# GpSimd computes the norms' scale by a power, and ScalarE normalises every second tile

**Profile.** The page is one execution under the profiler, slowest core; times in us unless marked ns, Lnnn a source line. Parts: engine busy times, 40 slices in busy tenths (PEclk is TensorE's granted clock), DMA queues, the critical chain, the costliest instruction groups (busy, mean ns, idle before and its releaser), DMA issues. The chain is left out here.

```text
span 740.8 us, 13201 instructions
## 1 busy us (share of the span) xinstructions
PE 674.7 (91%) x4508; PEld 583.2 (79%) x4508; DVE 372.9 (50%) x905; ACT 275.6 (37%) x561; POOL 205.3 (28%) x208
## 2 busy tenths in 40 slices
PE   4998899999979999987889989999999879899997
PEld 2466879869959999965767788899998557778886
DVE  6764621343563344447777575353435567776111
ACT  4311421350234444253445533335341435454312
POOL 3832000120002443320644106445342216440000
PEclk9999989999999999999799999999999989999999
DMA  3602154150164554447876017588633588740542
GB/s 101 165 13 49 26 140 102 52 143 1 40 167 118 166 139 91 70 89 200 216 192 124 17 45 216 158 185 202 153 63 60 127 199 237 177 82 1 139 113 69
DMA packets 90218, 86.10 MB, mean 116 GB/s; under 512 B 21345, under 2 KB 78196, under 8 KB 90152
## 3 DMA queue, kind: packets, MB, share of 16 engines
q1 hardware_dynamic: 78632, 69.83, 36.8%
q0 software_dynamic: 10240, 14.64, 10.1%
q10 hardware_dynamic: 1296, 0.98, 0.5%
HBM read 60.95 MB, written 24.60 MB: 115 GB/s over the span
## 5 line engine op out<-in xcount | busy, mean ns | idle before, releaser
L2403 POOL DMA_INDIRECT sum_scratch<-area,f_row_index x48 | 74.8, 1559 | 163.2 <-DVE area L2326 137.9
L2077 PE MATMUL psum<-w,area 128*112 128x192 f32 (+1 forms) x576 | 96.2, 326 | 0.0
L2077 PEld LDWEIGHTS psum<-w,area 128*112 128x112 f32 (+1 forms) x576 | 93.5, 183 | 0.0
L288 PE MATMUL psum<-ident 128*128 128x128 f32 x624 | 81.8, 289 | 4.6 <-issue 1.4
L288 PEld LDWEIGHTS psum<-ident 128*128 128x128 f32 x624 | 77.8, 203 | 6.7 <-issue 5.3
L857 DVE TENSOR_REDUCE neg_max<-psum 128x4 f32<-128x1024 f32 x48 | 58.6, 1220 | 21.0 <-PE psum L757 20.7
L2184 DVE TENSOR_TENSOR q_parts<-w,q_parts 128x1536 fp32r<-128x1536 f32 x16 | 28.1, 1757 | 78.7 <-ACT q_parts L2114 78.7
L905 POOL TENSOR_TENSOR shift<-ident,neg_max 128x256 fp32r<-128x256 f32 x48 | 38.1, 794 | 69.4 <-DVE neg_max L857 61.1
L769 PE MATMUL psum<-q_parts,k_parts 128*128 128x256 f32 x192 | 54.2, 312 | 0.4
L757 PE MATMUL psum<-k_parts,q_parts 128*128 128x256 f32 x192 | 36.5, 316 | 17.9 <-DMA k_parts<-k_scratch 12.1
L770 PE MATMUL psum<-shift,ones_r 128*128 128x256 f32 x192 | 50.1, 291 | 0.0
(11 more groups left out here) (277 smaller groups left out, 1368.8 us busy)
## 6 DMA issues: line engine op xcount, KB each, us to landing
w<-in_f_w_dram SPq DMA_DIRECT2D x32, 576.0 KB, 4.4
w<-in_f_w_dram SPq DMA_DIRECT2D x16, 384.0 KB, 4.8
w<-in_f_w_dram SPq DMA_DIRECT2D x32, 192.0 KB, 5.4
q_parts<-q_scratch SPq DMA_DIRECT2D x32, 192.0 KB, 3.7
q_scratch<-area SPq DMA_DIRECT2D x18, 192.0 KB, 2.5
q_parts<-q_scratch SPq DMA_DIRECT2D x32, 96.0 KB, 3.1
k_parts<-k_scratch SPq DMA_DIRECT2D x42, 64.0 KB, 3.4
sorted_scratch<-zeros POOLq DMA_DIRECT2D x1, 2412.0 KB, 13.4
```

Of the source, the lines that this page charges most:

```text
L288: pe.matmul(net.psum[:, bank, 0:P], net.ident[:, :], net.ident[:, :], start=True, stop=True)
L2077: ins = pe.matmul(out, x.hidden[:, fc, R * c:R * (c + 1)], net.w2[:, b, fc, :], start=(fc == 0), stop=(fc == FCH - 1))
L2403: pool.indirect_dma_start(net.sum_dram[:, :], bass.IndirectOffsetOnAxis(ap=row_index[0:size, b, c:c + 1], axis=0), x.y[0:size, b, c, :], N ...
```

**Starting point.**

| | before |
|---|---|
| runs | 738.09, 741.63, 743.70 us; median 741.63 us |
| span of the profiled execution | 740.8 us |
| busy: TensorE, VectorE, ScalarE, GpSimd | 674.7, 372.9, 275.6, 205.3 us |
| statistics on VectorE (L332, L335) | 64 of 349 ns, 64 of 165 ns |
| deviation on ScalarE (L401) | 32 of 295 ns |
| table loads for it (L396) | 7 of 1283 ns |
| reciprocal on VectorE (L340) | 32 of 143 ns |
| normalising on VectorE (L343) | 64 of 377 ns |
| transposes on TensorE wait for the normalised tile | 12.5 us, 8 times |

**Computes.**

```python
def _ln_c(v, eps=1e-06):          # _ln_t is the same with eps=1e-05
    m = jnp.mean(v, axis=-1, keepdims=True)
    s = jnp.var(v, axis=-1, keepdims=True)
    return (v - m) / jnp.sqrt(s + eps)

x = x + _L0_conv_ref(_ln_c(x), ...)      # attention in small windows
t = _to_tokens(x)
t = t + _L0_ffn_ref(_ln_t(t), ...)       # one of 3 experts for each image
x = _from_tokens(t, x)
x = x + _L1_conv_ref(_ln_c(x), ...)      # Fourier mixer
t = t + _L1_ffn_ref(_ln_t(t), ...)       # 2 of 8 experts for each token
x = x + _L2_conv_ref(_ln_c(x), ...)      # attention
t = t + _L2_ffn_ref(_ln_t(t), ...)       # 2 of 8 experts for each token
x = x + _L3_conv_ref(_ln_c(x), ...)      # attention
t = t + _L3_ffn_ref(_ln_t(t), ...)       # one of 3 experts for each image
```

**Change tried.** GpSimd adds epsilon to the variances of a pair, raises the sum to the power of -0.5, and makes the negative mean times the scale. VectorE normalises the first tile of the pair with mean and scale; ScalarE normalises the second as scale times x plus the bias (minus mean times scale). The square root on ScalarE with its table load and the reciprocal on VectorE are gone. Who reads normalised tiles waits for both engines. In the Fourier mixer's block GpSimd's part of the norm ahead of it stands behind the zero fill and the two DMA issues, and ahead of the bias.

```diff
--- before.py
+++ after.py
@@ -107,6 +107,8 @@
         self.eps = sb("eps", [P, 2])
         self.table_in = sb("table_in", [P, 1])
         self.rstd = sb("rstd", [P, TILES])
+        self.less_mean = sb("less_mean", [P, TILES])
+        self.half = sb("half", [P, 2])
         self.v_tok = sb("v_tok", [P, TILES, D])
         self.neg_max = sb("neg_max", [P, HEADS, 2])
         self.inv_sum = sb("inv_sum", [P, HEADS, 2])
@@ -270,6 +272,7 @@
         def _(dve):
             dve.memset(net.eps[:, 0:1], 1e-6)
             dve.memset(net.eps[:, 1:2], 1e-5)
+            dve.memset(net.half[:, :], -0.5)
             dve.memset(net.ones[:, :], 1.0)
             dve.memset(net.v_stage[:, :, :, :], 0.0).then_inc(prep.own, 1)
             dve.wait_ge(prep.own, 1)
@@ -324,6 +327,7 @@
         self.aggregated = net.sem(tag + "_aggregated")
         self.rstd_ready = net.sem(tag + "_rstd_ready")
         self.normed = net.sem(tag + "_normed")
+        self.normed_second = net.sem(tag + "_normed_second")
         self.turned = net.sem(tag + "_turned")
 
     def stats(self, dve, q):
@@ -335,14 +339,25 @@
             dve.bn_aggr(net.mean_var[:, t, :], net.bn[:, t, :]).then_inc(self.aggregated, 1)
 
     def normalise(self, dve, q):
-        net = self.net
-        dve.wait_ge(self.std_ready, q + 1)
-        dve.reciprocal(net.rstd[:, 2 * q:2 * q + 2], net.std[:, 2 * q:2 * q + 2]).then_inc(self.rstd_ready, 1)
+        net, t = self.net, 2 * q
         dve.wait_ge(self.rstd_ready, q + 1)
-        for t in (2 * q, 2 * q + 1):
-            ins = dve.tensor_scalar(net.x_norm[:, t, 0:D], net.x_res[:, t, :], net.mean_var[:, t, 0:1],
-                                    net.rstd[:, t:t + 1], ALU.subtract, ALU.mult)
-        ins.then_inc(self.normed, 1)
+        dve.tensor_scalar(net.x_norm[:, t, 0:D], net.x_res[:, t, :], net.mean_var[:, t, 0:1],
+                          net.rstd[:, t:t + 1], ALU.subtract, ALU.mult).then_inc(self.normed, 1)
+
+    def scale(self, pool, q):
+        net, tiles = self.net, slice(2 * q, 2 * q + 2)
+        gps = net.nc.gpsimd
+        pool.wait_ge(self.aggregated, 2 * q + 2)
+        gps.tensor_scalar(net.std[:, tiles], net.mean_var[:, tiles, 1], (1e-6, 1e-5)[self.which], None, ALU.add)
+        gps.tensor_scalar(net.less_mean[:, tiles], net.mean_var[:, tiles, 0], -1.0, None, ALU.mult).then_inc(self.std_ready, 1)
+        pool.wait_ge(self.std_ready, 2 * q + 1)
+        gps.tensor_tensor(net.rstd[:, tiles], net.std[:, tiles], net.half[:, :], ALU.pow).then_inc(self.std_ready, 1)
+        pool.wait_ge(self.std_ready, 2 * q + 2)
+        gps.tensor_tensor(net.less_mean[:, tiles], net.less_mean[:, tiles], net.rstd[:, tiles], ALU.mult).then_inc(self.rstd_ready, 1)
+
+    def pool(self, pool):
+        for q in range(PAIRS_OF_TILES):
+            self.scale(pool, q)
 
     def vector(self, dve, loaded=None):
         for q in range(-1, PAIRS_OF_TILES):
@@ -360,6 +375,7 @@
             if q > 0 and self.warm:
                 keep_busy(net, pe, BETWEEN_QUARTERS[2 if self.gate else self.which])
             pe.wait_ge(self.normed, q + 1)
+            pe.wait_ge(self.normed_second, q + 1)
             if q >= 2:
                 pe.wait_ge(self.x_chan_ready, q)
             self.turn(pe, q, self.BANKS[q])
@@ -391,15 +407,11 @@
         if q == PAIRS_OF_TILES - 1:
             ins.then_inc(self.gate_ps, 1)
 
-    def bring_table(self, act):
-
-        act.activation(self.net.table_in[:, :], self.net.eps[:, 0:1], ACT.Sqrt)
-
-    def deviation(self, act, q):
-        net = self.net
-        act.wait_ge(self.aggregated, 2 * q + 2)
-        act.activation(net.std[:, 2 * q:2 * q + 2], net.mean_var[:, 2 * q:2 * q + 2, 1], ACT.Sqrt,
-                       bias=net.eps[:, self.which:self.which + 1]).then_inc(self.std_ready, 1)
+    def normalise_second(self, act, q):
+        net, t = self.net, 2 * q + 1
+        act.wait_ge(self.rstd_ready, q + 1)
+        act.activation(net.x_norm[:, t, 0:D], net.x_res[:, t, :], ACT.Identity, bias=net.less_mean[:, t:t + 1],
+                       scale=net.rstd[:, t:t + 1]).then_inc(self.normed_second, 1)
 
     def take_turned(self, act, q, banks):
         net = self.net
@@ -410,10 +422,9 @@
 
     def scalar(self, act):
 
-        self.bring_table(act)
         for q in range(PAIRS_OF_TILES + 1):
             if q < PAIRS_OF_TILES:
-                self.deviation(act, q)
+                self.normalise_second(act, q)
             if q > 0:
                 self.take_turned(act, q - 1, self.BANKS[q - 1])
                 if self.split:
@@ -422,12 +433,14 @@
     def split_high(self, act, q):
         net, tiles = self.net, slice(2 * q, 2 * q + 2)
         act.wait_ge(self.normed, q + 1)
+        act.wait_ge(self.normed_second, q + 1)
         act.copy(net.experts.high[:, tiles, :], net.x_norm[:, tiles, 0:D]).then_inc(self.tokens_high, 1)
 
     def split_low(self, dve, q):
         net, tiles = self.net, slice(2 * q, 2 * q + 2)
         dve.wait_ge(self.tokens_high, q + 1)
         dve.wait_ge(self.normed, q + 1)
+        dve.wait_ge(self.normed_second, q + 1)
         dve.tensor_tensor(net.experts.low[:, tiles, :], net.x_norm[:, tiles, 0:D], net.experts.high[:, tiles, :], ALU.subtract)
 
 
@@ -453,6 +466,10 @@
         @block.tensor
         def _(pe):
             norm.tensor(pe)
+
+        @block.gpsimd
+        def _(pool):
+            norm.pool(pool)
 
 
 def start_loads(net, queue, loads, loaded):
@@ -1453,6 +1474,7 @@
             for n in range(8):
                 i, half = n // 2, n % 2
                 pe.wait_ge(before.normed, i + 1)
+                pe.wait_ge(before.normed_second, i + 1)
                 for k in range(2):
                     ins = pe.matmul(ps[0:HC, n, 0:2 * BINS], net.x_norm[:, 2 * i + k, HC * half:HC * (half + 1)],
                                     f.fwd[:, k, :], start=(k == 0), stop=(k == 1))
@@ -1497,10 +1519,9 @@
 
         @block.scalar
         def _(act):
-            before.bring_table(act)
             for q in range(IMGS + 1):
                 if q < IMGS:
-                    before.deviation(act, q)
+                    before.normalise_second(act, q)
                 if q > 0:
                     for n in (2 * q - 2, 2 * q - 1):
                         act.wait_ge(spec_ps, n + 1)
@@ -1554,9 +1575,12 @@
             nc.gpsimd.dma_start(every, net.zeros[:, :, :].to_broadcast([P, E_MOE * SLOTS_MAX // P, ROW])).then_inc(slots_zeroed, DMA)
             nc.gpsimd.dma_start(net.sum_dram[TOK:, :].rearrange("(n p) f -> p n f", p=P),
                                 net.zeros[:, :, 0:D].to_broadcast([P, SLOTS_MAX // P, D])).then_inc(slots_zeroed, DMA)
+            before.pool(pool)
             pool.wait_ge(before.normed, PAIRS_OF_TILES)
+            pool.wait_ge(before.normed_second, PAIRS_OF_TILES)
             nc.gpsimd.tensor_tensor(net.x_res[:, :, :], net.x_res[:, :, :],
                                     f.bb[:, :, :].to_broadcast([P, TILES, D]), ALU.add).then_inc(bias_in, 1)
+            norm.pool(pool)
             pool.wait_ge(slots_zeroed, 2 * DMA)
 
 
```

**Effect.** Run time went up by 0.65%.

The changed kernel takes 747.33 us (median of ten runs, 739.46 to 750.54) against 741.92 us before (ten runs too, the three of the table before among them); the medians lie 5.4 us apart. The ratio of the two sets of runs is 1.0065, 95% interval 1.0041 to 1.0090, which is 4.8 us slower. The profiled execution took 745.1 us, against 740.8. The forecast was 739 us.

The account below looks back on a forecast made before the run. In the last attention output VectorE set the pace at 2.16 us a pair, TensorE close behind. Gains of 4.0 us less 1.5 us lost ahead of the Fourier mixer gave 2.5 us net: 739.0 us, range 735.0 to 746.0.

Parts of the forecast that it names:

- the four operations: Chain of four small GpSimd operations ahead of the Fourier mixer, estimated at 1 us from 0.1 us for the smallest plus waits.
- the chain hides behind VectorE's statistics of the next pair: In the norms other than the one ahead of the Fourier mixer, GpSimd's chain was to be hidden by these statistics.
- The first norm and the two reloads: First norm to gain 0.7 us, the two norms that reload the tokens 0.3 us each.
- The prediction's own way to the other side: GpSimd's power over a microsecond, chain 2 us or more pacing all pairs; about 750 us; slower by over 1%: 0.14.
- The attention outputs: In each of three, pairs behind the first gain about 0.3 us each, some 0.9 us, until TensorE's 1.7 to 1.8 us.
- The Fourier mixer: Norm ahead of it: GpSimd's scale waits behind two DMAs, spectrum starts about 149.3 us instead of 147.97; 1.5 us lost.
- The norm behind the Fourier mixer: Bound by TensorE, so it gains nothing.
- The table loads: Removed loads (1.28 us) mostly in ScalarE's idle time; the one that held a first deviation hides behind TensorE's projections.
- The eight norms: The change acts in eight norms of some 10 to 16 us each, about 100 of 741 us.

**Why the prediction was wrong.**

Main cause: GpSimd makes the scale of a pair by four operations one behind the other, which take 1.65 us from pair to pair, and all engines of a norm wait for the last of them. In the first norm and in the two that read the tokens back (the reloads) this cost 1.35, 1.24 and 1.25 us, from the first statistics to the last copy of transposed tiles. In such a reload the first transposes came 0.81 us later, since VectorE has only the statistics of the second pair to make meanwhile and then waits. The next two pairs added 0.14 us, at 1.65 us a pair instead of 1.56. The last pair, whose statistics are made early, added 0.28 us. The norm ahead of the Fourier mixer, where the chain stands behind two DMA issues on GpSimd, lost 2.24 us. Two runs show the cause from both sides. With GpSimd's scale alone, and both tiles normalised on VectorE, the kernel took 748.5 us, 0.81% more than before (0.51 to 1.12%); with ScalarE taking the second tile alone, and the scale made by square root and reciprocal as before, it took 739.6 us, a ratio of 0.998 (0.994 to 1.001). The change measured 747.3 us, 0.65% more.

The step that failed first is the size of one term. The prediction put the four operations at 1 us, from a memset of one number in each partition on GpSimd that took 0.10 us, and said that no row timed the power. In the profile after, the power takes 0.71 us, the other three 0.20 to 0.23 us each, and with some 0.3 us of gaps between them that makes 1.65 us. The memset was not the nearest row: the smallest operation on GpSimd that reads a tile, a copy of 192 numbers in each partition, took 0.34 us in the trace before. Most of the miss is the power. With a product in its place the whole kernel can't be compared (858.0 us, since the tokens then go to other experts and a layer runs a further round), but the norms can: the chain took 1.13 us, the first norm fell from 9.66 to 7.78 us and the second reload from 9.30 to 7.84. That is 0.5 and 0.2 us below the kernel before, where gains of 0.7 and 0.3 were forecast. So the estimate fits a chain without the power, but by luck: 0.4 us of operations and 0.6 us of waits were assumed, where operations took 0.8 us and gaps 0.3.

From that size a second step failed, that elsewhere the chain hides behind VectorE's statistics of the next pair. In the first norm VectorE waited 0.92 us for GpSimd behind these statistics, and still 0.39 us with the product in place of the power. A chain that serves every pair is also a rate, and 1.65 us a pair is above the 1.35 us that a pair took in a reload when ScalarE had the second tile and GpSimd no part. The first norm and the two reloads, forecast to gain 0.7, 0.3 and 0.3 us, lost 1.35, 1.24 and 1.25. The prediction's own way to the other side, a slow power on GpSimd that sets the pace of all pairs, 750 us, was the mechanism. It was tied to a power of over a microsecond and a chain of 2 us; 0.71 us and 1.65 us were enough, though not for all pairs: the second and the last attention output got shorter, and the norm behind the Fourier mixer took no longer.

The attention outputs were forecast to gain 0.9 us each. In the last one the mechanism was right, as TensorE's transposes and warming products are the bound: its transposes follow each other every 1.77 to 1.79 us, where the second and third pair had come after 2.14 and 2.16. These two gained 0.35 and 0.39 us. The last pair had followed after 1.82 us before the change too, having no statistics behind it, and gained 0.04 us where 0.3 was forecast; and the first transposes came 0.22 us later for the late scale. That leaves 0.56 us. The forecast's own rows, 1.7 to 1.8 us of TensorE work and 0.17 us of idle time, don't add up to the 2.16 us from which it took the gain; the work was read rightly, and the idle time in the row is less than the room that there was. The second attention output gained 0.32 us for another reason: TensorE runs eight more products between the pairs there, its third and fourth transposes come after 2.16 and 2.00 us (2.16 and 2.04 before), and only the second pair gained, 0.48 us.

The first attention output took 1.20 us longer, and that one is open. TensorE's granted clock fell to 0.50 there in the changed kernel, in the projection, 3.6 us ahead of the norm's first statistics; in the kernel before it stayed at 1.00. The same fall shows in the traces of the two variants that keep both parts of the change (a product for the power, and GpSimd's scales moved), and in neither of those that have one part alone. With one trace each this doesn't show whether the change brings it about; the mean over the whole kernel is 0.971 before and after.

The Fourier mixer was forecast right in kind: GpSimd's first scale stands behind two DMA issues. The stretch lost 2.24 us where 1.5 us were forecast (the forecast start of the spectrum, 149.3 us against 147.97, makes 1.3). The four operations took 1.6 us there instead of 1.0. With the four scales moved ahead of the issues the stretch fell from 15.98 to 13.88 us, against 13.74 before, since the chain then runs beside TensorE's opening products. With the place kept and a product for the power it took 15.45 us. So the place is what exposes the chain, and the power is worth 0.5 us of the loss. In the time of the whole the 2 us of the move couldn't be told apart. The norm behind the Fourier mixer took 17.02 us both times, as forecast, with TensorE busy in all of them.

The table loads were judged rightly but for one. Twelve of eighteen table loads of 1.28 us went away, 15.4 us of ScalarE's time; ScalarE idled 51.2 us before the deviations, and with square root and reciprocal put back, all eighteen loads with them, the kernel was as fast as before. In the first norm, though, no projection hid the load: the first deviation began at 7.25 us, 0.46 us after its variances at 6.79.

A rival was put to the test and fell: that the second tile on ScalarE, 0.55 us instead of 0.38 on VectorE, is what costs. In the run with a product for the power ScalarE did the same work in the same time, and the first norm and the second reload were shorter than before the change.

Adding it up: first norm and reloads 3.84 us, Fourier mixer 2.24 us, less 0.88 us in two attention outputs, gives 5.2 us, against 4.8 us measured (3.0 to 6.7 us by the interval). That the two lie so close is in part luck. The sum leaves out the first attention output, 1.2 us longer, and the stretches between the norms, which differ by up to 3.5 us each way in this pair of traces and are 2.1 us shorter together, for causes that no run here shows. The single norms and the runs that change one part are the stronger evidence. The eight norms took 8 to 17 us each before the change, 88 us in all, where the prediction said 10 to 16 and about 100; nothing hangs on that.

**What to carry to other kernels.**

Work moved to an idle engine has to be priced there both as a latency and as a rate: sum the operations that one item needs, one behind the other, hold the sum against the work that is to hide it for the first and the last item, and against the pace of the engines that it serves in between. For a chain of tiny operations the number and the kind of the operations make the price: on two numbers in each partition three took about 0.2 us each and the power 0.71. So one or two operations on a busy engine (0.30 us and 0.14 us on ScalarE and VectorE here) can beat four on an idle one (1.65 us). And an engine that also issues DMAs isn't free at once: what stands ahead in its program order is part of the latency.

**What the runs showed of the hardware.**

The power on GpSimd costs 0.71 us where a product of the same shape costs 0.19 us, so the function, not the call, is some 0.5 us for two numbers in each partition.

On ScalarE, an operation on half as many elements took longer. The groups of ScalarE after the change, with busy us and mean ns:

```profile
L413 ACT ACTIVATE x_norm<-x_res,less_mean,rstd 128x192 f32<-128x192 f32 x32 | 17.5, 548 | 91.7 <-POOL less_mean L356 91.7
...
L437 ACT CAST k_parts<-x_norm 128x384 fp32r<-128x384 f32 x4 | 2.1, 516 | 0.0
```

Normalising 192 numbers in each partition, with scale and bias read from tiles, takes 548 ns; a plain cast of 384 takes 516 ns. The Trainium skill, "ScalarE: Activation LUTs", section "What ACT_TABLE_LOAD costs", gives an activation with immediate scale and bias 186 ns and 0.833 ns for each element, and about 93 ns more for each operand read by pointer. For 192 elements and two pointers that makes 532 ns by estimate, and for the cast, taken as one without pointers, 506 ns; the trace's 548 and 516 ns agree to about 3%.
